# Key copies of the first layer's stack issued by ScalarE, query copies by SyncE

**Profiler page.** How to read it: one execution, slowest core, us unless ns; L and a number is a source line. 1 busy time by engine, 2 the same in 40 slices (tenths; PEclk the granted TensorE clock), 3 DMA queues, 4 the chain that set the end, 5 groups by cost and what they waited for, 6 DMA issues and landing times. The chain is left out here.

```text
span 546.2 us, 9614 instructions
## 1 busy us (share of the span) xinstructions
PE 441.4 (81%) x3644; PEld 295.1 (54%) x3644; DVE 398.5 (73%) x738; ACT 242.8 (44%) x326; POOL 79.2 (15%) x124
## 2 busy tenths in 40 slices
PE   0758589789999999999999999996995854559655
PEld 0244246467577667757756775774754643323233
DVE  5855815756997888799699889959876274279995
ACT  1024163155357347445733844563472413139562
POOL 6000001010111102011110201111010010003326
PEclk9978669999999999999999999998998985669968
DMA  8706005043305505321540431324050040000003
GB/s 247 240 1 175 0 3 154 20 103 100 96 3 145 147 1 119 113 63 42 133 117 0 117 83 34 74 46 118 1 118 3 1 115 3 1 0 1 0 19 134
DMA packets 35563, 39.45 MB, mean 72 GB/s; under 512 B 4640, under 2 KB 28624, under 8 KB 35536
## 3 DMA queue, kind: packets, MB, share of 16 engines
q1 hardware_dynamic: 35536, 39.09, 26.7%
HBM read 11.36 MB, written 2.10 MB: 25 GB/s over the span
## 5 line engine op out<-in xcount | busy, mean ns | idle before, releaser
L655 DVE TENSOR_REDUCE negm<-score 128x4 f32<-128x1024 f32 x64 | 75.7, 1218 | 17.7 <-PE score L1046 17.0
L867 ACT ACTIVATE pt<-score 128x1024 f32<-128x1024 f32 x64 | 62.0, 1026 | 13.6 <-PE score L1076 12.7
L985 PE MATMUL heads_out<-gpad,band 128*128 128x512 f32 x96 | 53.1, 674 | 18.1 <-DMA halo<-gpad 16.6
L1011 PE MATMUL bank<-xt,wqkv 128*128 128x256 f32 x256 | 64.0, 401 | 1.6 <-ACT xt L838 1.6
L1011 PEld LDWEIGHTS bank<-xt,wqkv 128*128 128x128 f32 x256 | 48.9, 198 | 15.2 <-issue 7.7
L482 POOL TENSOR_TENSOR hb<-h,bproj 128x512 f32<-128x512 f32 x16 | 20.3, 1272 | 191.3 <-DVE h L699 132.8
L1046 PE MATMUL score<-ks,qs 96*128 96x256 bf16 x256 | 39.4, 291 | 10.3 <-ACT qp L876 4.1
L1076 PE MATMUL score<-qs,ks 99*128 99x256 bf16 x256 | 36.9, 284 | 6.2 <-DMA qs<-mt 4.7
L872 ACT ACTIVATE kp<-kp,small 128x1024 f32<-128x1024 f32 x16 | 18.4, 1149 | 52.3 <-DVE kp L670 52.3
L850 ACT ACTIVATE qkf<-bank,bqk 128x256 f32<-128x256 f32 x64 | 26.7, 467 | 31.6 <-PE bank L1011 31.6
L985 PEld LDWEIGHTS heads_out<-gpad,band 128*128 128x128 f32 x96 | 17.9, 206 | 36.9 <-issue 34.9
(11 more groups left out here) (165 smaller groups left out, 804.3 us busy)
## 6 DMA issues: line engine op xcount, KB each, us to landing
qks<-parts SPq DMA_DIRECT2D x48, 256.0 KB, 4.3
xin<-in_x SPq DMA_DIRECT2D x8, 768.0 KB, 4.7
qs<-parts SPq DMA_DIRECT2D x48, 128.0 KB, 2.4
ks<-parts SPq DMA_DIRECT2D x48, 128.0 KB, 2.4
out_h<-hall SPq DMA_DIRECT2D x8, 256.0 KB, 2.1
wqkv<-in_L_attn_w_qkv SPq DMA_DIRECT2D x1, 768.0 KB, 5.0
wqkv<-in_L_attn_W_qkv SPq DMA_DIRECT2D x1, 768.0 KB, 6.4
kp<-in_L_ffn_w_down SPq DMA_DIRECT2D x1, 704.0 KB, 7.6
```

Of the source, the lines that this page charges most:

```text
L655: v.tensor_reduce(negm[0][:, t, n:n + 4], score[g % 2][:, :, :].rearrange("p a (b s) -> p (a b) s", b=2), AX.X, ALU.max, negate=True).then ...
L867: a.activation(pt[:, g % 4].rearrange("p h t s -> p h (t s)"), score[g % 2][:, :, :], ACT.Exp).then_inc(exp_done, 1)
L985: last = mm(edges[:, o, :], band[:, o, dx, :], gpad[:, :, dx:dx + D], start=(dx == 0), stop=(dx == 2))
L1011: last = mm(dst[:, c * S:(c + 1) * S], wqkv[L][:, kc, col:col + P], xt[:, kc, :], start=(kc == 0), stop=(kc == KC - 1))
```

**Old kernel.**

| what | before |
|---|---|
| median of 3 runs | 545.91 us |
| the profiled execution, its own time | 548.02 us |
| its span in the profile | 546.2 us |
| PE busy | 441.4 us (81%) |
| DVE busy | 398.5 us (73%) |
| ACT busy | 242.8 us (44%) |
| mean granted clock of TensorE | 0.914 |
| `qs<-parts`, `ks<-parts` DMAs | 48 and 48, 128 KB each, 2.4 us from issue to landing |

**Computes.**

```python
def _L0_attn_ref(x, w_qkv, b_qkv, w_proj, b_proj):
    b, l, c = x.shape
    n, d = (NUM_HEADS, HEAD_DIM)          # 16 heads of 16
    qkv = x @ w_qkv + b_qkv
    qkv = qkv.reshape(b, l, 3 * n, d)
    q, k, v = (qkv[:, :, :n], qkv[:, :, n:2 * n], qkv[:, :, 2 * n:])
    attn = SCALE * jnp.einsum('binc,bjnc->bnij', q, k)
    attn = jax.nn.softmax(attn.astype(jnp.float32), axis=-1).astype(q.dtype)
    out = jnp.einsum('bnij,bjnc->binc', attn, v)
    out = out.reshape(b, l, c)
    return out @ w_proj + b_proj

h = _L0_tok_ref(x, L0_tok_scharr)
h = h + _L0_attn_ref(_layernorm(h, axis=-1), ...)
h = h + _L0_ffn_ref(_layernorm(h, axis=-1), L0_ffn_weight)
h = h + _L1_attn_ref(_layernorm(h, axis=-1), ...)
h = h + _L1_ffn_ref(_layernorm(h, axis=-1), ...)
```

**Patch.** The key copies of the first layer are issued by ScalarE: the three of the high part right after it is written, the two of the middle part behind the copy of the turned heads, the one of the low part behind the copy of the second layer's maxima. SyncE keeps the query copies. Number, size and contents of the DMAs stay as they are.

```diff
-            def stack0(qk, row, pi):
+            def stack0(row, pi):
 
-                dst = (qs0, ks0)[qk][row:STACK:PRODUCTS].rearrange("d (n c) s -> d n (c s)", c=2)
-                sp.dma_start(dst, parts[0][:, pi, 2 * qk:2 * qk + 2, :].rearrange("p c s -> p (c s)")).then_inc(stack_in[0], 16)
+                dst = qs0[row:STACK:PRODUCTS].rearrange("d (n c) s -> d n (c s)", c=2)
+                sp.dma_start(dst, parts[0][:, pi, 0:2, :].rearrange("p c s -> p (c s)")).then_inc(stack_in[0], 16)
...
                 for row in ROWS_OF_PART[pi]:
                     if L == 0:
-                        stack0(0, row, pi)
+                        stack0(row, pi)
                     else:
                         stack1(row, pi)
-                if L == 0:
-                    for row in KEY_ROWS_OF_PART[pi]:
-                        stack0(1, row, pi)
...
+            def stack_keys(b, pi):
+
+                if pi == 0:
+                    act.wait_ge(high[0], b + 1)
+                else:
+                    act.wait_ge(rest[0], b * 3 + (1 + pi))
+                for row in KEY_ROWS_OF_PART[pi]:
+                    dst = ks0[row:STACK:PRODUCTS].rearrange("d (n c) s -> d n (c s)", c=2)
+                    act.dma_start(dst, parts[0][:, pi, 2:4, :].rearrange("p c s -> p (c s)")).then_inc(stack_in[0], 16)
...
                 if here[0]:
                     biased(i, 0, 1)
                     high_parts(i, 0)
+                    stack_keys(i, 0)
                     if first(i):
                         turned_weights()
                 if here[-1]:
                     heads_turned(i - 1, 0)
+                if here[0]:
+                    stack_keys(i, 1)
                 if here[-2]:
                     key_exp(i - 2, 0)
                     max_rows(i - 2, 1)
+                if here[0]:
+                    stack_keys(i, 2)
+                if here[-2]:
                     key_exp(i - 2, 1)
```

**Predicted.** TensorE was taken to bound the stretch, any delay before the row scores being paid in every image. 8 x 0.3 + 1.2 = 3.6 us gave 549.5, raised to 551.0 us for a little mutual hold-up of SyncE and ScalarE; range 546 to 564.

**Outcome.** Slower: a run takes 1.4% more time than it did.

The changed kernel took 556.81 us (median of 4 runs, 551.75 to 557.36) against 546.23 us of the kernel before on the same chip: the ratio estimated from these runs is 1.0141, 95% interval 1.0100 to 1.0182. It is slower, by about 7.7 us going by the ratio; the two medians lie 10.6 us apart, and one of the four runs took only 551.75 us. The profiled execution took 556.85 us, its span is 554.1 us (before: 548.02 and 546.2).

The account below looks back on a forecast made before the run.

Parts of the forecast that it names:

- the two engines holding each other up: Every image: SyncE and ScalarE issuing at once, three issues take up to 3.8 us, 15 us in all, 565; no own chance.
- The middle images: Projection's wait for the head copy: three issues of 1.92 us move that copy from 275.56 to 275.9, 0.3 us more per image.
- 8 x 0.3: Term of the sum: the head copy's extra 0.3 us, read from a middle image, paid in every image.
- Image 0: Three issues ahead of the weight copies that the convolution waits for: 0.7 of 1.92 us hidden, 1.2 us added.
- The last key copy: Issued after the copy of the maxima; in a middle image lands at 284.8, just in time for scores at 284.92, shifted 285.2.
- no gain: Last image: last key copy lands at 377.1, scores start at 377.15 already, so the 2.99 us wait for keys stays.

**Why the prediction was right about the direction and short of the size.**

The prediction was 551.0 us with a range of 546 to 564 and a chance of 0.65 for slower; measured were 556.8 us, and by the ratio 1.4% (about 7.7 us) more than before. Direction and bottleneck were right, the likeliest time was too low: its sum had 3.6 us, and 1.5 us on top for the two engines holding each other up at issue, which hardly happened; that this brought 551.0 us nearer to the measured time was luck.

**Main cause.** Three DMA issues on ScalarE (the key copies of the high part), 1.9 to 2.2 us, stand ahead of an activation that TensorE already waits for: the copy of the turned heads (the head copy) in images 1 to 7, and in image 0 the weight copies. With those three issues moved behind that activation, and all else of the change kept, the kernel took 1.0009 times the time before (0.9986 to 1.0031): no loss is left that can be measured. With all copies issued by SyncE, and ScalarE kept busy for 1.93 us at the same place by five activations that nothing reads, the kernel took 1.0088 times the time before (1.0057 to 1.0119). Over the whole run TensorE's wait for the head copy rose from 4.5 to 7.7 us.

**The middle images: right.** There the prediction reasoned that three issues of 1.92 us push the head copy from 275.56 to 275.9 and add 0.3 us per image. The three issues took 1.89 us, the wait rose by 0.36 us and the period from 46.8 to 47.2 us.

**"8 x 0.3": the step that failed.** It took one middle image for all eight. In image 0 there is no head copy to delay, and in the last image the delay cost nothing (below), so five images are like the middle one, at 0.41 us each. The miss is image 1. There the 16 score matmuls of the second layer that stand ahead of the turning of the heads in a middle image are not there yet, so before the change the head copy started 2.17 us after ScalarE began to write the high part, against 2.67 us in the middle image; behind the three issues it started 3.02 and 3.03 us after that. The projection's wait rose from 0.73 to 1.58 us, by 0.85. The earlier head copy and the wait of 0.73 us were in the trace of before and would have shown it. With the early issues in image 1 alone the kernel was already 0.42% (0.11 to 0.72) slower, 2.3 us.

**The clock: not in the sum.** The sum counted waits only. With the early issues in image 1 alone, the queries' and keys' 16 matmuls that follow 20 us behind the longer wait took 5.28 us, instead of 4.01 us in a kernel without them there (5.30 us in the changed kernel, 4.29 before the change). The granted clock fell in both of the first two at that point, after TensorE had waited 2.9 us for VectorE, but to a mean of 0.54 instead of 0.72 from 20 to 26 us into the image, and 0.90 instead of 1.00 in the six behind: it stayed at the lower of its two levels (1.2 GHz of 2.4) for longer. With ScalarE kept busy by activations instead, the wait in image 1 was 1.34 us and those matmuls took 3.90 us; from where on a wait costs clock was not found.

**Image 0: right in kind, too small.** 1.2 us were predicted from an issue time of 1.92 us; the three issues took 2.24 us there, 0.3 us more. A small activation of 0.20 us that had run in ScalarE's idle time before now stood behind them, ahead of the weight copies. The convolution's wait for the weights rose from 1.53 to 3.21 us, by 1.7. With the early issues in image 0 alone the kernel was 0.53% (0.25 to 0.81) slower, 2.9 us.

**The last key copy: no cost, as predicted, but not "no gain".** The prediction let it go out at the end of the copy of the maxima, and found that just in time in a middle image and without gain in the last. It went out 0.08 us after that copy's start in a middle image, which is 0.3 us more slack than reckoned, and 0.11 us ahead of it in the last image. There the row scores started 10.03 us after ScalarE began to write the high part, against 10.61 before, and TensorE waited 2.39 us for the keys, against 2.99: 0.6 us were gained. The head copy's delay, with TensorE's wait for it up from 0.31 to 0.90 us, cost nothing in that image, since TensorE then waited 1.39 instead of 1.97 us for VectorE. But the stretch of the last image was longer even so, 30.02 for 29.01 us, at a granted clock of 0.89 for 0.94.

**The two engines holding each other up: hardly at issue.** The prediction's 565 us needed three issues on ScalarE to take 3.8 us while SyncE issues too; they took 1.89 us in a middle image and 2.24 us at most. What did change is the landing, from 2.4 us to 4.1 for the query copies and 3.7 for the key copies, presumably because more copies are in flight at once. It is not what cost the time: the row scores waited for the key copies only in the last image, and less than before; and with the key copies still landing in 3.7 us (the query copies in 2.9) but issued behind the head copy, no time was lost. The Trainium skill, page "DMA: Bandwidth & Descriptors", section "Issuing engines are not separate DMA queues", says that DMAs from several engines end on the same 16 DMA engines and that issuing on several at once saves only the sequencer's time; the landing that grew from 2.4 to about 4 us fits that. Here the sequencer's time saved on SyncE was worth nothing that could be measured (ratio 1.0009 with the issues behind the head copy), while the same time on ScalarE was worth about 7.7 us.

**What stays open.** About 2 us of the difference between the two profiles lie behind the last image's high part, in a lower granted clock (0.89 for 0.94 there, 0.74 for 0.76 in the feed-forward part). With the early issues in the last image alone that low clock was there as well in the profile, but the time was 0.9994 times that of before, since only 4 of 10 runs had it (by their mean clock, 0.909 or below), and of the kernel before 18 of 46 have such a mean. With the early issues in images 1 to 7 it was 9 of 10 runs, with ScalarE kept busy by activations all 6, and of the changed kernel 3 of 4; in these the mean also holds what the clock lost in image 0 or 1, so it doesn't tell the end's share alone. What decides the clock at the end was not found.

**What to carry to other kernels.**

A DMA issue is free only where nobody waits for the instruction that stands behind it. Before issues are moved to another engine, look at what stands behind them in its order: if the trace has a wait on that instruction, even of 0.3 us, every issue ahead of it may be added; put the issues right behind it instead. Look at the first images of a pipeline on their own, since there fewer stages hide a delay, and ask of each delay what takes it up. In the last image here a later wait for VectorE took up 0.6 us whole, while in image 1 a delay of 0.85 us cost 2.1 us, with what the clock lost behind it.

**What the runs showed of the hardware.**

- A DMA issue doesn't wait for the activation ahead of it on ScalarE: it went out 0.05 us after the head copy's start (280.86 for 280.81), which runs 0.60 us, and 0.08 us after that of the maxima in a middle image, and in the last image 0.11 us ahead of it. Behind an activation the issues cost that activation nothing.
- An activation does wait for the issues ahead of it: behind three issues of 2.24 us ScalarE's next activation in image 0 came 2.32 us after the one ahead of them.
- Issuing on two engines at once hardly lengthens an issue (three on ScalarE took 1.89 us in the middle images and 2.24 us at most, where three on SyncE alone had taken 1.92), but the copies of 128 KB landed in 3.7 to 4.1 us instead of 2.4. With ScalarE's first issues 1.6 us later than that and five in a row, the query copies landed in 2.9 us, the key copies in 3.7.
- A wait of TensorE that is 0.85 us longer lengthened 16 matmuls that start 20 us behind its end by 1.27 us; one that is 0.61 us longer than before (1.34 for 0.73 us) didn't lengthen them (3.90 us, for 4.01 to 4.29).
- The mean granted clock over a run takes one of a few values (0.908 or 0.914, mostly, for the kernel before), and spans go with it: 546.6 to 548.7 us at 0.908, 543.0 to 547.2 at 0.913 or 0.914.
